# Feed-forward maxima over partitions: from GpSimd's all-reduce to TensorE and VectorE

### What does this kernel compute?

```python
def act_qdq(x):
    qmax = 2.0 ** (ACT_BITS - 1) - 1.0
    scale = jnp.maximum(jnp.max(jnp.abs(x)) / qmax, 1e-12)
    return jnp.clip(jnp.round(x / scale), -qmax - 1.0, qmax) * scale
...
x = act_qdq(x)
up = act_qdq(x @ lpbq_dequant(w_up).T)
gate = act_qdq(x @ lpbq_dequant(w_gate).T)
sig = fixed_qdq_u16(jax.nn.sigmoid(gate))
gate = act_qdq(gate * sig)
o = act_qdq(gate * up)
return o @ lpbq_dequant(w_down).T
```

### Which lines change?

GpSimd no longer takes part in the maxima. TensorE transposes the column of `amax` into one row of PSUM bank 4, VectorE takes the maximum of that row (one element), and a product with a row of ones puts it into all 128 partitions of a PSUM column, from which VectorE makes the scale. Bank 4 is kept for this, so gate and up rotate through seven banks. The fifth weight remainder moves ahead of scale 0; on TensorE maximum 0 stands behind the turning of weight groups 6 and 7, maximum 1 behind up groups 12 and 13, and maxima 2 to 4 behind the last up group.

```diff
-            for n in range(5):
-                pool.wait_ge(amax_ready, n + 1)
-                nc.gpsimd.partition_all_reduce(gmax[:, n:n + 1], amax[:, n:n + 1], P, RMAX).then_inc(gmax_ready, 1)
...
-            return bank[(0, 1, 2, 3, 5, 6, 7, 4)[r % 8]]
+            return bank[(0, 1, 2, 3, 5, 6, 7)[r % GBANKS]]
...
+        GBANKS = 7
+        MAX_BANK = 4
+        GATE_MAX_AFTER = 2 * FC + 1
...
+            def spread_max(n):
+                pe.wait_ge(amax_ready, n + 1)
+                nc.tensor.transpose(bank[MAX_BANK][0:1, 0:P], amax[:, n:n + 1], ident_sb[:]).then_inc(amax_turned, 1)
+                pe.wait_ge(gmax_row, n + 1)
+                nc.tensor.matmul(bank[MAX_BANK][:, P:P + 1], ones_sb[:], gmax[:, n:n + 1], start=True,
+                                 stop=True).then_inc(gmax_ready, 1)
+
+            pe.wait_ge(w_low, MAX_BANK + 1)
+            spread_max(0)
...
                 if r == 2:
+                    pe.wait_ge(scale_parts, 1)
                     turn_weights(WGROUPS - 1)
...
-                if r >= 8:
-                    pe.wait_ge(gu_copied, r - 7)
+                if r >= GBANKS:
+                    pe.wait_ge(gu_copied, r - GBANKS + 1)
...
+                if r == GATE_MAX_AFTER:
+                    pe.wait_ge(w_low, WGROUPS)
+                    spread_max(1)
+            for n in range(2, 5):
+                spread_max(n)
...
+            def max_of_row(n):
+                dve.wait_ge(amax_turned, n + 1)
+                nc.vector.tensor_reduce(gmax[:, n:n + 1], bank[MAX_BANK][0:1, 0:P], AX.X, ALU.max).then_inc(gmax_row, 1)
...
                 if part_no == 0:
+                    max_of_row(n)
                     dve.wait_ge(gmax_ready, n + 1)
-                    ins = nc.vector.tensor_scalar(s, gmax[:, n:n + 1], 1.0 / ACT_QMAX if n == 0 else t, MIN_SCALE, ALU.mult, ALU.max)
+                    ins = nc.vector.tensor_scalar(s, bank[MAX_BANK][:, P:P + 1], 1.0 / ACT_QMAX if n == 0 else t, MIN_SCALE, ALU.mult, ALU.max)
...
             weights_low(3)
+            weights_low(4)
             scale_of(0)
...
-            for r in range(4, WGROUPS):
+            for r in range(5, WGROUPS):
                 weights_low(r)
```

More of the change, by code:

```diff
@@ L16 @@
 U8 = mybir.dt.uint8
-RMAX = bass.bass_isa.ReduceOp.max
 P = 128
@@ L140, in build @@
         amax = sb("amax", [P, 5])
-        gmax = sb("gmax", [P, 5])
+        gmax = sb("gmax", [1, 5])
+        ones_sb = sb("ones_sb", [1, P])
         scl = sb("scl", [P, 5, 4])
@@ L176, in build @@
         amax_ready, gmax_ready, scale_parts = sem("amax_ready"), sem("gmax_ready"), sem("scale_parts")
+        amax_turned, gmax_row = sem("amax_turned"), sem("gmax_row")
         units_done = sem("units_done")
@@ L225, in bank_of @@
         def bank_of(r):
-            return bank[(0, 1, 2, 3, 5, 6, 7, 4)[r % 8]]
+            return bank[(0, 1, 2, 3, 5, 6, 7)[r % GBANKS]]
         def group(r):
             return r // (2 * FC), r // FC % 2, r % FC
-        FILLS = 7
+        GBANKS = 7
+        MAX_BANK = 4
+        GATE_MAX_AFTER = 2 * FC + 1
+        FILLS = 8
         TOKENS_AFTER = 4
@@ L298, in _ @@
             nc.gpsimd.memset(amax[:], 0.0).then_inc(fill_done, 1)
+            nc.gpsimd.memset(ones_sb[:], 1.0).then_inc(fill_done, 1)
             def normalize_tokens(c, n):
```

### Where does the old version spend its time?

How to read it: one execution, slowest core, us unless ns; L and a number is a source line. 1 busy time by engine, 2 the same in 40 slices (tenths; PEclk the granted TensorE clock), 3 DMA queues, 4 the chain that set the end, 5 groups by cost and what they waited for, 6 DMA issues and landing times.

```text
span 354.2 us, 6952 instructions
## 1 busy us (share of the span) xinstructions
PE 262.2 (74%) x2014; PEld 221.2 (62%) x2014; DVE 295.5 (83%) x706; ACT 202.0 (57%) x437; POOL 174.1 (49%) x155
## 2 busy tenths in 40 slices
PE   0199498978889889888988988848972799500593
PEld 0189488746767667766766776637751799400593
DVE  1328997989999999999999999997693758999954
ACT  3169445537777777767777676735420547947301
POOL 1348964618678777877877787790071000000000
PEclk9999878999999999999999999985995699955599
DMA  7995600000000000000000000000000000000002
GB/s 230 288 355 117 162 6 2 0 0 3 0 3 0 0 0 0 0 0 0 0 0 0 0 0 0 0 0 0 2 1 0 0 2 1 0 0 0 2 0 93
DMA packets 6749, 11.20 MB, mean 32 GB/s; under 512 B 563, under 2 KB 4643, under 8 KB 6636
## 3 DMA queue, kind: packets, MB, share of 16 engines
q1 hardware_dynamic: 6096, 10.42, 9.9%
q0 software_dynamic: 80, 0.29, 0.3%
q10 hardware_dynamic: 560, 0.33, 0.3%
HBM read 10.19 MB, written 0.85 MB: 31 GB/s over the span
## 4 chain that ended last, share of the span: by engine, by line
PE 31%; DVE 30%; issue 24%; ACT 7%; POOL 2%; DVEq 2%; DMA 2%; SPq 0%; POOLq 0%; ACTq 0%
PE bank L512 5%; DVE qm L837 5%; PE bank L491 4%; DVE region_ctx L903 4%; PE bank L594 4%; PE bank L603 4%; PE bank L470 4%; PE bank L428 3%; ACT region_ctx L694 3%; PE bank L438 3%; DVE rsum L913 3%; PE bank L445 2%; DMA region_ctx<-in_ctxT 2%; DVE wscale L814 2%; DVE part L1065 2%
## 5 line engine op out<-in xcount | busy, mean ns | idle before, releaser
L694 ACT ACTIVATE region_ctx<-region_ctx,nmax 100x361 f32<-100x361 f32 x128 | 76.4, 598 | 50.1 <-DVE nmax L903 50.1
L349 POOL TENSOR_TENSOR region_ctx<-region_bias,mask_add 100x722 f32<-100x722 f32 x64 | 100.4, 1572 | 5.2 <-DVE nmax L903 1.7
L512 PE MATMUL bank<-ident_sb,region_ctx 100*121 100x100 f32 x384 | 66.1, 281 | 23.6 <-ACT region_ctx L694 23.5
L512 PEld LDWEIGHTS bank<-ident_sb,region_ctx 100*121 100x121 f32 x384 | 55.3, 187 | 40.0 <-ACT region_ctx L694 27.0
L470 PE MATMUL bank<-region_k,qm 128*100 (+1 forms) x256 | 72.1, 365 | 1.8 <-issue 1.8
L837 DVE TENSOR_SCALAR qm<-region_q,hmask_sb 128x100 fp32r (+1 forms) x128 | 72.8, 631 | 0.0
L903 DVE CUSTOM_DVE_ANT_0 region_ctx<-bank,region_ctx 100x361 f32<-100x361 f32 x128 | 63.2, 514 | 5.9 <-PE bank L470 3.3
L707 ACT COPY region_w<-bank 121x300 f32<-121x300 f32 x128 | 50.6, 395 | 4.1 <-PE bank L512 3.9
L491 PE MATMUL bank<-region_w,region_x 121*64 121x100 f32 x768 | 48.1, 261 | 0.5 <-ACT region_w L707 0.5
L334 POOL TENSOR_TENSOR qm<-region_q,hmask_sb 128x400 fp32r<-128x400 f32 x32 | 27.3, 853 | 40.3 <-PE bank L470 34.7
L491 PEld LDWEIGHTS bank<-region_w,region_x 121*64 121x64 f32 x768 | 35.5, 139 | 7.0 <-ACT region_w L707 0.7
(11 more groups left out here) (102 smaller groups left out, 364.6 us busy)
## 6 DMA issues: line engine op xcount, KB each, us to landing
region_ctx<-in_ctxT SPq DMA_DIRECT2D x8, 363.0 KB, 10.8
region_bias<-rel_row SPq DMA_DIRECT2D x1, 2256.2 KB
x_sb<-in_x SPq DMA_DIRECT2D x1, 800.0 KB
out_y<-x_sb SPq DMA_DIRECT2D x4, 200.0 KB
region_ffw<-in_w_gate SPq DMA_DIRECT2D x1, 768.0 KB, 13.0
region_ffw<-in_w_up SPq DMA_DIRECT2D x1, 768.0 KB, 14.9
region_ffw<-in_w_down SPq DMA_DIRECT2D x1, 768.0 KB, 14.8
region_w<-in_wqT SPq DMA_DIRECT2D x1, 512.0 KB, 10.2
```

Source lines behind the costliest of these rows:

```text
L349: nc.gpsimd.tensor_tensor(mbias[:, g % 2, h:h + GH // 2], bias_sb[:, g * GH + h // 2:g * GH + h // 2 + GH // 2 + 1:GH // 2, :], mask_add[: ...
L512: mm = nc.tensor.transpose(bk[0:KT, t * TQ:(t + 1) * TQ], prob[:, j % 4, t * KT:(t + 1) * KT], ident_sb[0:TQ, 0:TQ])
L694: nc.scalar.activation(prob[:, j % 4, 0:TK], prob[:, j % 4, 0:TK], ACT.Exp, bias=nmax[:, j % 4:j % 4 + 1], scale=-1.0).then_inc(prob_ready, 1)
```

### How fast was the old version?

| | before |
|---|---|
| median of three runs | 355.29 us |
| the profiled execution | 356.06 us |
| its span in the profile | 354.2 us |
| VectorE busy | 295.5 us (83%) |
| TensorE busy, products | 262.2 us (74%) |
| ScalarE busy | 202.0 us (57%) |
| GpSimd busy | 174.1 us (49%) |
| the five all-reduces together, busy | 1.8 us |

### What did the forecast say?

VectorE was taken to bound most of the feed-forward part, with everything waiting for one maximum over partitions at each of five scales. Terms of +3.2 and -2.9 gave +0.3 us: 355.5 us, range 353.0 to 357.6.

### What happened to the run time?

Faster: a run takes 1.0% less time than it did.

The changed kernel takes 351.95 us (median of 14 runs, 350.05 to 353.24) where the kernel before took 355.39 us beside it (14 runs, 353.43 to 357.71). The ratio is 0.9896, with a 95% interval of 0.9871 to 0.9921. The profiled execution took 352.21 us, its span is 350.4 us.

A forecast was written before the change was run, and what follows sets the result against it.

The forecast's parts named there:

- The step that failed: At the first maximum: the 5.4 us wait belongs to the instruction's first use; removing it brings scale and gate products 2.9 us earlier.
- The feed-forward sum: Over the five maxima of the feed-forward part: +3.2 us against -2.9, so +0.3 us, no real change.
- Scale 0: At the first maximum: transpose with handover 0.4 us, row maximum 0.3, product 0.3; scale starts near 270.5, 2.9 us earlier.
- The later maxima: At maxima two to five: a chain of about 1.1 us replaces 0.55 us; +3.2 us in all.
- The second: At the second maximum: it must also wait for two up groups queued ahead on TensorE, +1.2 us.
- The others: Third maximum: busy VectorE must stop for row maximum and product, +0.7 us; fourth and fifth, TensorE at half clock, +0.7, +0.6.
- The clock: Before the gate products: shorter idle time brings full clock earlier, giving 353.3 us; chance of over 0.5% faster 0.29.
- The 2.2 us named: In the first 4.9 us of the gate products: the most that an earlier full clock would save.

### Why was the prediction wrong, and where it was right?

**The main cause was outside the part that was looked at.** The prediction summed the feed-forward part alone: 2.9 us gained at the first maximum, 3.2 us lost at the later four, 355.5 us in all, no real change. The time fell by 3.4 us, from 355.39 to 351.95, and that came from the kernel's first 16 us. The kernel before ended on GpSimd's all-reduce; GpSimd then idled 12.2 us at the start, ahead of its first ordinary two-input operation, the last 7.8 us of it with the operation's data ready. TensorE's first products waited for that operation until 16.28 us; without all-reduces they start at 9.43. Three runs show that the all-reduce at the end is the cause. With one unread ordinary operation behind the last all-reduce, the kernel before took 351.03 against 354.79 us. With an unread all-reduce put last into the changed kernel, for which no engine waits, the gain was lost (356.27). With an ordinary operation behind that, it was back (352.59). In the traces the first products started at 9.1 to 9.4 us in the three kernels without an all-reduce in last place, and at 15.9 to 16.3 us in the three with one. What one execution leaves in GpSimd is thus, by all that these runs show, part of the time of the next.

**The step that failed** is the one from a wait of 5.4 us ahead of the first all-reduce to a gain in the feed-forward part alone. The prediction gave that wait "to the first use of the instruction", and the runs agree: where GpSimd reached the first all-reduce early, it followed its maximum by 0.14 us. But the step stopped half way: if the engine has to change over to the all-reduce, it has to change back too, and the ordinary operation that pays is the first one of the next execution. The prediction put this term at nothing; it measured 3.7 and 3.8 us by the medians of the two pairs of kernels that differ only in an ordinary operation behind the last all-reduce. The profile of the kernel before had a line for it: the first products of the context idled 16.9 us, 16.3 of them until that GpSimd operation.

**The feed-forward sum came out near, in part by luck.** It said +0.3 us; the traces show -0.13 from the first amax to the end. But the terms that it named measured -2.81 and +4.08, so +1.27 us. What took that back are 1.4 us that the sum had left out: 0.57 in the gate products, 0.18 ahead of the last maximum, and 0.66 behind the last scale, where the first 5 us of the last products had a mean clock of 0.70 in place of 0.58.

- Scale 0: 2.9 us earlier forecast, 2.81 measured. The remaining wait is the chain of transpose (0.42 us), row maximum (0.28) and product (0.58), behind the turned weights, as argued.
- The later maxima: +3.2 us forecast, +4.08 measured (1.25, 0.95, 0.94, 0.94). The second, held by two up groups on TensorE, was right (1.2 forecast). The others were under-sized, mostly because the product with ones, one column wide, takes 0.58 us at half clock and not 0.3; the transpose with its handover takes 0.54 and not 0.4. At the last maximum it is 1.49 us from amax's end to the scale, where the all-reduce needed 0.55.
- The clock: the rival that the shorter idle time of TensorE ahead of the gate products would bring the full clock back sooner fits the traces, but is small. The first 4.9 us of these products had a mean clock of 0.67 in place of 0.55, and from the first of them to the gate's maximum it takes 16.44 in place of 17.01 us. That goes with the idle time over all six kernels: the four that take maximum 0 by TensorE, which then idles 3.2 us, need 16.31 to 16.58 us; the two with GpSimd's, where it idles 6.4 to 7.1 us, need 17.01 and 17.22. No run changed the idle time alone. The 2.2 us named were an upper bound; 0.6 us came.

**The two halves apart.** Taking only the first maximum by TensorE and leaving the others to GpSimd took 351.27 us, as good as the change, though its start idles 11.8 us. There the feed-forward part has the gain at scale 0 without the 4.1 us at the later maxima. The gap ahead of the first all-reduce costs it nothing, since it passes while GpSimd waits for the gate's maximum. So the change removed two waits of GpSimd, the one at the start and the one at the first maximum, and the slower later maxima took back what the second one gave. The two gains together, the first maximum by TensorE and an ordinary operation behind GpSimd's last all-reduce, were not run; an estimate from the medians is 351.27 less 3.7, about 347.6 us.

**What stays open.** The head start shrinks: the attention loop begins 5.1 us earlier, yet amax 0 is only 3.67 us earlier. Between 75 and 100 us the granted clock was 0.86 after the change and 1.00 before; in the kernels whose start was free it was 0.86, 0.93 and 0.90, in those whose start idled 1.00 each time. From the loop's first product to amax 0 the free ones needed 189.2 to 191.1 us, the others 188.3 to 189.0. Against the 189.0 us of the kernel before, the three free ones thus lost 0.2 to 2.1 us, in single traces. That goes with a stretch of half clock at the loop's start; that the clock is the cause, and why it falls there, was not tried. Nor was it tried what kernel runs ahead of the measured one: that the state comes over from the execution before is read from the order of the operations.

### What carries over to other kernels?

When GpSimd uses an instruction that shows an unexplained idle time ahead of its first use, count the way back too: look at the engine's first operations in the profile, since what one execution leaves in the engine is paid at the start of the next. The way to the all-reduce cost nothing where GpSimd reached it 23.7 us before its data; the way back cost time although GpSimd had to wait for data at the start anyway, and one cheap unread operation at the end of its program moved it off the path (351.03 against 354.79 us). And a maximum over partitions by transpose, row maximum and product is slower than GpSimd's all-reduce once that is in place (1.49 against 0.55 us here), so in this kernel it paid only at the first maximum.

### What had not been expected of the hardware

- The last operation of an execution changes the time of the next: 355.4 or 354.8 us with the all-reduce last, 351.0 and 352.6 us with one ordinary operation behind it.
- GpSimd's idle time at the start, 11.6 to 12.2 us in the three kernels with the all-reduce last, is longer than the 5.7 to 6.9 us in the middle or at the end, but part of it is the wait for data. From the end of the cast that it reads, the first two-input operation starts after 6.8 to 7.8 us, near the 6.9 us of the end. Either the way back begins only when the data are there, or it begins earlier and takes longer at the start, where the DMA moved 228 and 316 GB/s (two windows of 10 us in the kernel before). No run tells the two apart.
- The profile shows no instruction in these gaps, only "issue", and the way to the all-reduce runs ahead of that instruction's own wait: with the first maximum taken by TensorE the all-reduce of the second followed its amax by 0.14 us.
- A product of one column took TensorE 0.58 us at half clock and 0.38 at full clock, recorded as two instructions, more than the transpose of 128 columns (0.37 and 0.27 us).
